# Graph attention layer: value tables made in two halves of two heads each

**Profile.** The page is one execution under the profiler, slowest core; times in us unless marked ns, Lnnn a source line. Parts: engine busy times, 40 slices in busy tenths (PEclk is TensorE's granted clock), DMA queues, the critical chain, the costliest instruction groups (busy, mean ns, idle before and its releaser), DMA issues.

```text
span 2008.1 us, 83258 instructions
## 1 busy us (share of the span) xinstructions
PE 1669.1 (83%) x37063; PEld 1642.9 (82%) x37063; DVE 1847.9 (92%) x2056; ACT 1697.6 (85%) x1791; POOL 224.7 (11%) x105
## 2 busy tenths in 40 slices
PE   5006889979897889889897899989897899989894
PEld 5006889979897889889897899979897898979894
DVE  6446799999999999999999999999999999999995
ACT  4327889979898999979898999979998999978892
POOL 0000010040102210030102200031102101031102
PEclk8558999999999999999999999989999999989997
DMA  7997957667675767657666676757676676756221
GB/s 226 195 197 233 320 190 251 225 197 241 213 233 197 231 198 251 229 197 221 230 213 211 211 229 218 237 192 239 215 231 207 217 239 215 234 193 197 59 67 30
DMA packets 254879, 418.06 MB, mean 208 GB/s; under 512 B 14656, under 2 KB 121536, under 8 KB 252608
## 3 DMA queue, kind: packets, MB, share of 16 engines
q1 hardware_dynamic: 254656, 414.84, 65.9%
HBM read 397.48 MB, written 17.30 MB: 207 GB/s over the span
## 4 chain that ended last, share of the span: by engine, by line
ACT 45%; DVE 21%; PE 14%; issue 9%; DMA 8%; SPq 1%; POOL 1%; DVEq 0%; ACTq 0%; POOLq 0%
ACT bmask L430 42%; PE psum L325 12%; DVE bmask L565 7%; DVE bmask L577 5%; DVE cmask L583 4%; DMA v_scratch<-vt 4%; ACT acache L404 3%; DMA abuf<-in_adj_dram 2%; DVE acc L589 2%; DMA vring<-v_scratch 1%; PE trp L305 1%; PE psum L270 1%; SPq L190 1%; DVE st L631 1%; DVE vt L519 0%
## 5 line engine op out<-in xcount | busy, mean ns | idle before, releaser
L430 ACT ACTIVATE bmask<-lrow,rtab 128x1024 fp8e4<-128x1024 f32 x1450 | 1543.3, 1158 | 10.3 <-PE psum L325 10.1
L325 PE MATMUL psum<-vring,bmask 128*128 128x99 bf16 x16384 | 839.3, 210 | 144.0 <-DMA vring<-v_scratch 71.8
L325 PE MATMUL psum<-vring,cmask 128*128 128x99 bf16 x16384 | 838.4, 210 | 85.8 <-DVE cmask L583 78.9
L325 PEld LDWEIGHTS psum<-vring,bmask 128*128 128x128 fp8e4 x16384 | 777.3, 99 | 155.0 <-issue 147.3
L325 PEld LDWEIGHTS psum<-vring,cmask 128*128 128x128 fp8e4 x16384 | 773.0, 99 | 97.1 <-issue 78.9
L577 DVE TENSOR_TENSOR bmask<-bmask,acache 128x1024 int32<-128x1024 int32 x512 | 632.7, 1236 | 47.1 <-ACT bmask L430 41.3
L583 DVE TENSOR_TENSOR cmask<-acache,bmask 128x1024 int32<-128x1024 int32 x512 | 655.3, 1280 | 15.4 <-PE psum L325 15.1
L565 DVE TENSOR_SCALAR bmask<-lrow,rtab 128x1024 fp8e4<-128x1024 f32 x598 | 500.4, 849 | 0.0
L404 ACT CAST acache<-trp 128x512 int32<-128x512 f32 x256 | 150.4, 587 | 165.8 <-PE trp L305 165.6
L685 POOL TENSOR_TENSOR late<-acc,wgt 128x1024 f32<-128x1024 f32 x16 | 45.0, 2811 | 1550.9 <-DVE wgt L619 1550.9
L305 PE MATMUL trp<-pack,abuf 128*128 128x32 bf16 x4096 | 144.5, 177 | 74.1 <-ACT acache L404 47.1
(11 more groups left out here) (55 smaller groups left out, 227.0 us busy)
## 6 DMA issues: line engine op xcount, KB each, us to landing
abuf<-in_adj_dram SPq DMA_DIRECT2D x256, 1024.0 KB, 8.0
vring<-v_scratch SPq DMA_DIRECT2D x512, 198.0 KB, 3.4
lrow<-l_scratch SPq DMA_DIRECT2D x16, 1024.0 KB, 10.9
v_scratch<-vt SPq DMA_DIRECT2D x32, 396.0 KB, 14.6
bmask<-in_x_dram SPq DMA_DIRECT2D x16, 256.0 KB, 3.0
late<-in_x_dram SPq DMA_DIRECT2D x32, 128.0 KB, 4.9
out_dram<-late SPq DMA_DIRECT2D x32, 128.0 KB, 6.0
l_scratch<-cmask SPq DMA_DIRECT2D x1, 128.0 KB, 4.5
```

Source lines behind the costliest of these rows:

```text
L325: return nc.tensor.matmul(psum[:, bank, at * S3:(at + 1) * S3], mask[:, i, j * P:(j + 1) * P], vring[:, slot, i, col:col + S3], start=open ...
L430: last = nc.scalar.activation(bmask[:, q % 4, h, i], lrow[:, p, h], ACT.Relu, bias=rtab[:, t, H + hh:H + hh + 1], scale=BIG, saturate=False)
```

**Starting point.**

| | us |
|---|---|
| median of 3 runs | 2017.09 (2015.11 to 2019.75) |
| the profiled execution, its own time | 2009.87 |
| its span in the profile | 2008.1 |
| VectorE busy | 1847.9 (92%) |
| ScalarE busy | 1697.6 (85%) |
| TensorE busy | 1669.1 (83%) |
| idle time of ScalarE ahead of its table copies, L409 | 74.3, of it 71.2 for the stores of the table |
| the 32 stores of the table, issue to landing | 14.6 each (median) |
| the 512 loads of table slices, issue to landing | 3.4 each (median) |

**Task.**

```python
mask = (A + eye) > 0
Wh = (x @ W.T).reshape(n, 4, 32)
score_l = einsum('nhd,hd->nh', Wh, a_l)
score_r = einsum('nhd,hd->nh', Wh, a_r)
e = score_l[:, :, None] + score_r.T[None, :, :]
e = where(e >= 0, e, 0.2 * e)
e = where(mask[:, None, :], e, -inf)
out = einsum('nhm,mhd->nhd', softmax(e, axis=2), Wh).reshape(n, 128)
y = layernorm(x + elu(out))
```

**Patch.** A group of the table now holds 8 tiles and two heads in place of 4 tiles and four heads, so it has the same number of elements. The 8 groups of heads 0 and 1 are made ahead of the first pass. GpSimd copies the projected values of heads 2 and 3 out of the adjacency ring into `late` (`wh_b`), and the 8 groups of these heads are made during the first pass, one in every four steps. A group is stored by one DMA in place of two, whose source is one contiguous run in each partition. The loads wait for the one group that they read, where SyncE waited for all stores. Three table buffers stand in place of four, the working buffers of the early groups lie in the adjacency ring, `vv` has a tensor of its own, and the first load of the residual rows moves to the second pass.

```diff
-    G = 4
+    XG = NT // 4
+    G = 8
     NG = NT // G
+    EVERY_STEPS = STEPS // NG
-    VS = 4
+    VS = 3
-        vt = sb("vt", [P, VS, G, 2 * H, S3], bf16)
+        vt = sb("vt", [P, VS, G, 2 * HP, S3], bf16)
+        vv = sb("vv", [P, NT, H, 2], fp32)
...
+        vf.append(late[:, 0:VF].rearrange("p (i e) -> p i e", e=E))
+        vr.append(late[:, VF:2 * VF].rearrange("p (i e) -> p i e", e=E))
+        wh_b = late[:, 2 * VF:2 * VF + WB].rearrange("p (t w) -> p t w", w=HP * E)
...
# SyncE
             def load_v(q):
                 c, p, s = WHERE[q]
                 wait(sp, mm_done, q - 3)
+                if c == 0 and s % EVERY_STEPS == 0:
+                    n = p * NG + s // EVERY_STEPS
+                    sp.wait_ge(v_out[n % VS], 16 * (n // VS + 1))
                 sp.dma_start(vring[:, q % 4], v_dram[p, :, 2 * s:2 * s + 2]).then_inc(v_in[q % 4], 16)
 
-            def store_v(g):
-                sp.wait_ge(v_lo, g + 1)
-                for p in range(NP):
-                    dst = v_dram[p, :, G * g:G * g + G]
-                    src = vt[:, g % VS].rearrange("q t i e -> q t (i e)")[:, :, p * VW:(p + 1) * VW]
-                    sp.dma_start(dst, src).then_inc(v_out[g % VS], 16)
+            def store_v(n):
+
+                p, g = n // NG, n % NG
+                sp.wait_ge(v_lo, n + 1)
+                sp.dma_start(v_dram[p, :, G * g:G * g + G], vt[:, n % VS].rearrange("q t i e -> q t (i e)")).then_inc(v_out[n % VS], 16)
...
             for g in range(NG):
-                if g in (1, 4, 8, 11):
-                    load_block({1: 2, 4: 3, 8: 4, 11: 5}[g])
+                if g in (1, 3, 5, 7):
+                    load_block({1: 2, 3: 3, 5: 4, 7: 5}[g])
                 store_v(g)
-            for s in range(VS):
-                sp.wait_ge(v_out[s], 2 * 16 * NG // VS)
             for q in range(3):
                 load_v(q)
...
+                if q < STEPS + 1 and s % EVERY_STEPS == 0 and q > 0:
+                    store_v(NG + q // EVERY_STEPS - 1)
-                if s == 16 and p == 0:
+                if s == 16 and p == (0 if c else 1):
...
# ScalarE
+            def highest(n):
+                act.wait_ge(v_prod, n + 1)
+                if n >= VS:
+                    act.wait_ge(v_out[n % VS], 16 * (n // VS))
+                part(n, 0, vf[n % 2 if n < NG else 2], v_hi)
+
+            def middle(n):
+                act.wait_ge(v_rest, n + 1)
+                part(n, E, vr[n % 2 if n < NG else 2], v_mid)
...
                 if q > 0:
                     for n in TURNED[q - 1]:
                         evacuate(n)
+                if q < STEPS and s % EVERY_STEPS == 1:
+                    highest(NG + s // EVERY_STEPS)
+                if q < STEPS and s % EVERY_STEPS == 3:
+                    middle(NG + s // EVERY_STEPS)
...
# VectorE
                 mask_c(q)
+                if q <= STEPS and s % EVERY_STEPS == 0:
+                    if q > 0:
+                        lowest(NG + q // EVERY_STEPS - 1)
+                    if q < STEPS:
+                        weigh(NG + q // EVERY_STEPS)
+                if q < STEPS and s % EVERY_STEPS == 2:
+                    rest(NG + s // EVERY_STEPS)
...
# GpSimd
+            pool.wait_ge(wh_ones, 1)
+            nc.gpsimd.tensor_copy(wh_b[:, :, :], wh[:, :, HP * E:H * E]).then_inc(wh_moved, 1)
```

More of the change, by code:

```diff
@@ L100, in gat_kernel @@
         vrs = sb("vrs", [P, SUB], fp32)
+        vv = sb("vv", [P, NT, H, 2], fp32)
         rmax1 = sb("rmax1", [P, H], fp32)
         rmax = sb("rmax", [P, H], fp32)
-        LATE = ITEMS * DK + 5 * SUB * D
+        LATE = max(ITEMS * DK + 5 * SUB * D, (4 * G + NT) * HP * E)
         late = sb("late", [P, LATE], fp32)
@@ L109, in gat_kernel @@
         yout = pm.rearrange("p i d -> p (i d)").rearrange("p (j d) -> p j d", d=D)
-        VF = G * 2 * H * E
-        vf = late[:, 0:2 * VF].rearrange("p (s i e) -> p s i e", s=2, e=E)
-        vr = late[:, 2 * VF:4 * VF].rearrange("p (s i e) -> p s i e", s=2, e=E)
+        VF = G * 2 * HP * E
+        WB = NT * HP * E
         whole = acache.rearrange("p t n -> p (t n)").bitcast(fp32)
         wh = whole[:, (RING * CI) // 4 - NT * WH:].rearrange("p (t w) -> p t w", w=WH)
-        assert 2 * AHEAD * CI <= RING * CI - 4 * NT * WH
+        first = whole[:, (RING * CI) // 4 - NT * WH - 4 * VF:]
+        vf = [first[:, i * VF:(i + 1) * VF].rearrange("p (i e) -> p i e", e=E) for i in (0, 1)]
+        vr = [first[:, i * VF:(i + 1) * VF].rearrange("p (i e) -> p i e", e=E) for i in (2, 3)]
+        vf.append(late[:, 0:VF].rearrange("p (i e) -> p i e", e=E))
+        vr.append(late[:, VF:2 * VF].rearrange("p (i e) -> p i e", e=E))
+        wh_b = late[:, 2 * VF:2 * VF + WB].rearrange("p (t w) -> p t w", w=HP * E)
+        assert 2 * AHEAD * CI <= RING * CI - 4 * NT * WH - 16 * VF
         brow = bmask.rearrange("p s h i n -> p (s h i n)").bitcast(fp32)
@@ L124, in gat_kernel @@
         l_t = crow[:, 5 * NT * H:6 * NT * H].rearrange("p (a n) -> p a n", n=P)
-        vv = crow[:, 6 * NT * H:8 * NT * H].rearrange("p (t h b) -> p t h b", h=H, b=2)
         psum = ctx.enter_context(nc.psum_tensor("psum", [P, BANKS, 512], fp32))
@@ L137, in gat_kernel @@
         v_prod, v_hi, v_rest, v_mid, v_lo = (sem(s) for s in ("v_prod", "v_hi", "v_rest", "v_mid", "v_lo"))
+        wh_ones, wh_moved = sem("wh_ones"), sem("wh_moved")
         v_out = [sem(f"v_out{k}") for k in range(VS)]
@@ L198, in load_xr @@
                 if c == 0:
-                    sp.wait_ge(v_lo, NG)
+                    sp.wait_ge(v_lo, NP * NG)
                 for s in range(4):
@@ L210, in _ @@
             sp.dma_start(acol[:, 1:2], a_r.rearrange("h (k o) -> (h k) o", o=1)).then_inc(a_in, 16)
-            for g in range(NG):
+            for g in range(XG):
                 wait(sp, x_tr, g - 3)
@@ L282, in _ @@
                     project(g - 1)
-            project(NG - 1)
+            project(XG - 1)
             pe.wait_ge(tab_step, 1)
@@ L366, in _ @@
                 turn_pair(0, r, 0)
-            pe.wait_ge(wh_copied, 2 * NG)
+            pe.wait_ge(wh_copied, 2 * XG)
             pe.wait_ge(tl_done, 1)
@@ L405, in evacuate, with part @@
                                trp.rearrange("p i n -> p (i n)")).then_inc(evac_done, 1)
-            def part(g, e, src, done):
-                dst = vt[:, g % VS].rearrange("p t i e -> p (t i) e")
+            def part(n, e, src, done):
+                dst = vt[:, n % VS].rearrange("p t i e -> p (t i) e")
                 nc.scalar.copy(dst[:, :, e:e + E], src).then_inc(done, 1)
+            def highest(n):
[6 more added lines that the diff above has]
+                part(n, E, vr[n % 2 if n < NG else 2], v_mid)
             for g in range(NG + 1):
                 if g < NG:
[L413 to L416, removed]
+                    highest(g)
                 if g > 0:
[L418 to L421, removed]
+                    middle(g - 1)
+                    if g - 1 < AHEAD:
+                        evacuate(g - 1)
             def compare(q):
@@ L480, in _ @@
                 nc.vector.tensor_copy(x_t[:, g % 2], psum[:, g % 2, :]).then_inc(x_copied, 1)
-            dve.wait_ge(wh_copied, 2 * NG)
+            dve.wait_ge(wh_copied, 2 * XG)
             l_all, r_all = wh[:, :, H * E:H * E + H], wh[:, :, H * E + H:WH]
@@ L485, in _ @@
             nc.vector.tensor_reduce(rmax1[:, :], r_all.rearrange("p t h -> p h t"), AX.X, ALU.max).then_inc(rmax1_done, 1)
-            nc.vector.memset(wh[:, :, 0:H * E].rearrange("p t (h e) -> p t h e", e=E)[:, :, :, DK], 1.0)
+            nc.vector.memset(wh[:, :, 0:H * E].rearrange("p t (h e) -> p t h e", e=E)[:, :, :, DK], 1.0).then_inc(wh_ones, 1)
             nc.vector.tensor_scalar(rtab[:, :, 0:H], r_all, -1.0, None, ALU.mult)
@@ L497, in _, with weigh @@
             dve.wait_ge(vv_done, 2)
[L499 to L503, removed]
+            def weigh(n):
+                p, g = n // NG, n % NG
+                to = vf[n % 2 if n < NG else 2]
+                wait(dve, v_rest, n - (1 if n < NG else 0))
+                wait(dve, v_hi, n - (1 if n < NG else 0))
+                if n == NG:
+                    dve.wait_ge(wh_moved, 1)
+                w4 = (wh_b if p else wh)[:, G * g:G * g + G, 0:HP * E].rearrange("p t (h e) -> p t h e", e=E)
+                v5 = to.rearrange("p (t h b) e -> p t h b e", h=HP, b=2)
@@ L504, in weigh @@
                 for b in range(2):
-                    vb = vv[:, G * g:G * g + G, :, b].rearrange("p t (h o) -> p t h o", o=1).to_broadcast([P, G, H, E])
+                    vb = vv[:, G * g:G * g + G, p * HP:(p + 1) * HP, b].rearrange("p t (h o) -> p t h o", o=1).to_broadcast([P, G, HP, E])
                     last = nc.vector.tensor_tensor(v5[:, :, :, b], w4, vb, ALU.mult)
                 last.then_inc(v_prod, 1)
[L509 to L519, removed]
+            def rest(n):
+                k = n % 2 if n < NG else 2
```

(10 more changed lines are left out.)

**Predicted.** The DMA queues were taken to bound the kernel where the change acts. 78 us won before the first product less 24 given back in the first pass made 54 less, from 2017 to 1963 us; range 1945 to 1984, 8 cases of 10.

**Effect.**

| | before, us | after, us |
|---|---|---|
| median | 2016.1 (4 runs, 2011.67 to 2019.75) | 1955.84 (4 runs, 1946.29 to 1963.4) |
| span of the profiled execution | 2008.1 | 1954.3 |
| VectorE begins the first pass (first comparison) | 149.68 | 77.33 |
| first product on TensorE | 162.77 | 91.38 |
| first pass ends (VectorE takes the first sums) | 282.4 | 221.4 |

A forecast was written before the change was run, and what follows sets the result against it.

The forecast's parts named there:

- What bounds the stage before the first pass: Before the first pass, full DMA queues bind, slowed by stores reading 792-byte pieces; runs of 6336 bytes should get the faster rate.
- The first product at about 85 us, 78 earlier: At the end of the table stage, the first TensorE product was to fall at about 85 us, 78 earlier.
- The estimate of 50 us for 17 MB at 340 GB/s: Table stage: queues carry blocks 2 to 5, score rows and 6.5 MB of stores, 17 MB, in 50 us.
- the arithmetic of a group, 3.8 us, sets the pace: Table stage: products, remainder and lowest part take 3.8 us a group, so eight groups from 35 us end near 70.
- The pass grows by about 24 us: First pass, 119 us long before: the added work overlaps, so it grows by about 24 us, not by the sum.
- 16 us of VectorE: First pass: VectorE gets eight groups of 3.8 us, 31 us in all, against about 15 us of slack.
- 20 us of the queues: First pass: queues already at share 0.94 and 311 GB/s carry 6.5 MB more, some 20 us.
- Later passes stay as they are: All passes after the first stay unchanged, VectorE being busy for 112.8 of 115 us there.
- The strongest way to slower: First pass: stores stay slow (6.5 MB, 50 us), delay loads, half the early gain is lost; 2030 us; slower had chance 0.04.

**Why the prediction was right in its sum, and where a step of it failed.**

Forecast were 1963 us and 54 us less; measured were 1955.8 us and 60 less. The main cause is that the stores of the table now read long contiguous runs and no longer slow down the full queues. Two terms were off in opposite directions: 78 us to be won stood against 71.4 in the trace, and 24 us to be given back against 10.4. That the sum came so near is in part luck.

**What bounds the stage before the first pass: right.** It was said that the DMA queues are full there with slow stores, and that with source pieces of 6336 bytes in place of 792 they would run at the faster rate. The runs bear this out and make it the main cause of the outcome. With the table buffer padded so that a store reads 792-byte pieces again, and all else as after the change, the time was 0.9919 of before in place of 0.970: 44 of the 60 us gone. The other way round, with the wide pieces but both halves still ahead of the pass, it was 0.9808. So of about 60 us the wide pieces, with the rest of the change but without the halving, bring 39, and the halving with narrow pieces brings 16. How far the two help each other is not settled: the medians leave 5 us for it, less than their intervals, while by the spans of single traces the two bring 34 and 2 us, and both together 54. Loads that wait for single groups, put alone into the kernel before, gave 0.9987, with an interval that holds 1.

The Trainium skill ("DMA: Bandwidth & Descriptors", Specifications) states 512 bytes as the smallest transfer for line rate. The pieces here have 792 bytes and are above that, and still the queues, full in both cases, carried 223 GB/s with them and 351 with pieces of 6336, the stores and loads being the same. By that figure the width would have made no difference; the measurement decides against it for these stores. Whether the length of a piece or where it begins in memory is to blame was not tried.

**The first product at about 85 us, 78 earlier: the size was a little off.** It came at 91.4, 71.4 earlier. The estimate of 50 us for 17 MB at 340 GB/s began at 35 us, but the table begins at 37.4, and from there to the first product the queues took 54.0 us for 17.9 MB at 332 GB/s. GpSimd's new copy of the projected values (3.77 us) runs beside a small VectorE subtraction with two inputs in SBUF, which took 3.90 us in place of 0.43; that is 3.5 us ahead of the table. The Trainium skill ("SBUF — State Buffer", SBUF: two separate sides) describes the port pair that the two engines share as an exclusive lock in which the loser is blocked for the whole instruction; the trace agrees, as the subtraction ends 0.28 us after the copy. Within the stage it was said that the arithmetic of a group, 3.8 us, sets the pace. It did so only in part: VectorE was busy for 24.5 of 34 us there, and ScalarE still waited 15.8 us for stores.

**"The pass grows by about 24 us": this step failed.** It grew by 10.4 us from the first product to the sums, and by 11.4 from VectorE's first comparison (132.7 to 144.1). The two terms named for it were 16 us of VectorE (31 us of work less 15 us of slack) and 20 us of the queues. The 24 us lie above both, and no working led to them.

VectorE's slack was put too small. It stood at 15 us, by taking 3.3 us of work in each of 32 steps from the 119 us that follow the first product. But some of that work is done earlier: VectorE was busy for only 94.0 of those 119.6 us, which leaves 25.7, and for 103.3 of 132.7 us from its own first comparison, which leaves 29.4. With the second half's arithmetic kept and its stores left out, VectorE did 25.4 us more than with neither, and the pass was 2.2 us longer. The times were 1945.8 and 1944.4 us: the arithmetic is nearly free.

The queues, too, were taken as full at 311 GB/s. That was the rate of 30 us of the pass; over the whole of it they moved 274 GB/s at a share of 0.86 before, and 311 at 0.90 after. So 6.5 MB more did not cost the 20 us that were counted.

What the traces show in place of the 24 us is 11.4 in three parts, each the difference of two single traces: 4.9 us even without the second half, 2.2 more with its arithmetic, 4.3 more with its stores (a second execution of the kernel after gave 144.7 us for the pass, where the first gave 144.1). What causes the first part, and through which wait the stores work, was not isolated.

**Later passes stay as they are: right.** VectorE was busy for 112.8 of 115 us in the second pass before and for 112.7 of 115 after. From the first row weights to the last it took 1693.0 us before and 1699.0 and 1696.7 in two executions of after, so a loss of a few us there is possible and not shown.

**The strongest way to slower** was that the stores keep their low rate inside the first pass and hold up the loads behind them. It did not happen with the wide pieces: the stores cost the first pass about 4 us. With the narrow ones it did, as described: the first product came at 124.0 us, so about half of the early gain was lost, and the pass took 178 us for 144. The time was then 2004.3 us, still under before, and not 2030.

**What to carry to other kernels.**

When the queues are full, read the GB/s beside the share, and look at the stretch of memory that each partition gives to one store before moving the store elsewhere: making the runs contiguous, without the move, brought 39 of 60 us, and the move without it brought 16. Take an engine's slack from its measured busy time in a window, and let the work and the window be of the same stretch: 32 steps of VectorE's work were set against a window that began when it had already done 9 us of them. Work moved into a stage that is fed by loads may cost more through its transfers than through its arithmetic, so leave out each by itself to see which.

**What was not expected of the hardware.**

- With the queues full, the same store traffic in pieces of 792 bytes and of 6336 bytes went along with 223 GB/s and with 351 GB/s, and a store of 792 KB landed after 18.9 us and after 9.5.
- A GpSimd copy of 3.77 us held a VectorE subtraction of 0.43 us for as long as it ran (3.90 us).
- A DMA share of 0.94 did not mean that nothing more fits: 311 GB/s at 0.94 in 30 us of the first pass before, 360 GB/s at 1.02 in 30 us of it after, with other traffic in it.
- The table stage with narrow stores ended 9 us earlier in one execution than in another, with nothing changed ahead of its end. The kernel with these stores, in its median, took 2006.8 us on one chip and 2018.9 on another; that the two belong together is not shown.
